# Three reorderings in the attention pipeline of a vision layer

**Profile.** The page is one execution under the profiler, slowest core; times in us unless marked ns, Lnnn a source line. Parts: engine busy times, 40 slices in busy tenths (PEclk is TensorE's granted clock), DMA queues, the critical chain, the costliest instruction groups (busy, mean ns, idle before and its releaser), DMA issues. The chain is left out here.

```text
span 1533.4 us, 55898 instructions
## 1 busy us (share of the span) xinstructions
PE 1436.7 (94%) x16430; PEld 1189.4 (78%) x16430; DVE 1148.9 (75%) x3477; ACT 1176.0 (77%) x2882; POOL 997.2 (65%) x1619
## 2 busy tenths in 40 slices
PE   4799999999999999999999999999999985888897
PEld 3688888888888888888888888888888853777775
DVE  1477777777777777777777777777777754999996
ACT  0378888888888888888888888888888863888886
POOL 4666666666666666666666666666666413999995
PEclk8799999999999999999999999999999985899999
DMA  7667666666666666666666666667666301343442
GB/s 174 140 131 145 140 137 141 141 142 139 138 138 139 140 140 140 140 139 138 142 142 141 138 139 138 139 140 140 140 140 138 76 5 51 103 115 112 115 114 75
DMA packets 258263, 196.32 MB, mean 128 GB/s; under 512 B 25584, under 2 KB 257648, under 8 KB 258224
## 3 DMA queue, kind: packets, MB, share of 16 engines
q1 hardware_dynamic: 257936, 195.44, 60.6%
q10 hardware_dynamic: 288, 0.39, 0.1%
HBM read 91.79 MB, written 26.08 MB: 77 GB/s over the span
## 5 line engine op out<-in xcount | busy, mean ns | idle before, releaser
L515 DVE TENSOR_REDUCE rmax<-bank 98x2 f32<-98x392 f32 x1024 | 527.5, 557 | 108.2 <-PE bank L658 99.8
L406 ACT ACTIVATE probs<-two_banks 98x392 f32<-98x392 f32 x1024 | 476.9, 492 | 8.1 <-PE two_banks L666 7.9
L319 POOL COPY xcol<-xin 96x392 f32<-96x392 f32 x512 | 426.5, 862 | 19.2 <-DMA xin<-in_x 11.4
L701 PE MATMUL bank<-xstep,w_embed 128*128 128x196 f32 x1536 | 348.1, 350 | 9.9 <-DMA xstep<-xcol 9.9
L658 PE MATMUL bank<-kT,qT 64*98 64x196 f32 x2048 | 310.7, 271 | 7.1 <-ACT probs L406 3.5
L666 PE MATMUL two_banks<-qT,kT 64*98 64x196 f32 x2048 | 306.5, 274 | 1.7 <-ACT probs L406 1.6
L658 PEld LDWEIGHTS bank<-kT,qT 64*98 64x98 f32 x2048 | 222.5, 161 | 92.1 <-issue 52.9
L701 PEld LDWEIGHTS bank<-xstep,w_embed 128*128 128x128 f32 x1536 | 247.3, 192 | 23.8 <-issue 8.3
L666 PEld LDWEIGHTS two_banks<-qT,kT 64*98 64x98 f32 x2048 | 215.8, 162 | 5.2 <-ACT probs L406 2.9
L639 PE MATMUL bank<-probs,vpad 98*32 98x196 f32 x4096 | 201.5, 338 | 1.0
L328 POOL TENSOR_TENSOR kst<-xn,kst 98x256 fp32r<-98x256 f32 x128 | 94.2, 736 | 164.7 <-ACT kst L392 164.7
(11 more groups left out here) (102 smaller groups left out, 2637.6 us busy)
## 6 DMA issues: line engine op xcount, KB each, us to landing
xin<-in_x SPq DMA_DIRECT2D x384, 196.0 KB, 3.4
xstep<-xcol SPq DMA_DIRECT2D x768, 98.0 KB, 2.8
h_spill<-hT SPq DMA_DIRECT2D x128, 98.0 KB, 1.8
hin<-h_spill SPq DMA_DIRECT2D x64, 196.0 KB, 2.4
out<-fin SPq DMA_DIRECT2D x64, 196.0 KB
qT<-mT SPq DMA_DIRECT2D x128, 6.1 KB
oT<-in_L_tok_w SPq DMA_DIRECT2D x1, 384.0 KB, 3.7
oT<-in_L_attn_wo SPq DMA_DIRECT2D x1, 256.0 KB, 3.2
```

Of the source, the lines that this page charges most:

```text
L319: pool.tensor_copy(xcol[a.place % 2][:, per * j:per * j + per, :], columns[:, per * j:per * j + per, :]).then_inc(gathered, 1)
L406: nc.scalar.activation(buffer(t, u // 2)[:, e::2, :], P_SC[e][0:HALF, 0:2 * TOK], ACT.Exp)\
L515: nc.vector.reduce_max(rmax[a.place % 2][:, it, first:first + 2], P_MAX[u % 2][0:HALF, 0:2 * TOK].rearrange("p (q j) -> p q j", q=2), AX.X)\
L701: i = nc.tensor.matmul(P_EMB[:, 0:TOK].rearrange("p (f i) -> p f i", f=SPLIT), w_embed[:, step, :], xstep[a.place % 2][:, c, :, col:col + ...
```

**Old kernel.**

| what | value |
|---|---|
| median of 3 runs | 1538.01 us (1533.52 to 1539.15) |
| the profiled execution: time, span | 1535.22 us, 1533.4 us |
| busy share of the span: PE, PEld | 94%, 78% |
| busy share: DVE, ACT, POOL | 75%, 77%, 65% |
| 900 us of the first phase (200 to 1100 us) | 96 periods, 9.4 us each; PE busy 891.49 us, PEld 743.49, ACT 728.56, DVE 685.64, POOL 586.54; granted clock 1.00 |
| ahead of L658 (scores, maxima) in the 900 us | PEld idle 63.1 us |
| ahead of L715 (the shift's turn) in the 900 us | PEld idle 21.9 us |

**Reference program.**

```python
patches = img.reshape(B, C, Hp, p, Wp, p).transpose(0, 2, 4, 1, 3, 5).reshape(B, S, C * p * p)
h = jnp.einsum('bsk,ek->bse', patches, w) + b
...
q = jnp.einsum('bphc,hec->bhpe', xg, wq)
k = jnp.einsum('bphc,hec->bhpe', xg, wk)
v = jnp.einsum('bphc,hec->bhpe', xg, wv)
dots = jnp.einsum('bhie,bhje->bhij', q, k) * SCALE
attn = jax.nn.softmax(dots, axis=-1)
out = jnp.einsum('bhij,bhje->bhie', attn, v)
out = out.transpose(0, 2, 1, 3).reshape(b, p, h * e)
out = jnp.einsum('bpi,di->bpd', out, wo)
mean = out.mean(axis=(0, 1))
var = out.var(axis=(0, 1))
```

**Change tried.** Three orders are changed, the work itself is not. On TensorE the projection of image t-1 goes ahead of the last half of the embedding of t+5, and ScalarE copies it out ahead of the embedding. On ScalarE the first two exponentials go ahead of the keys' hi parts. On TensorE the turn of the weighted values goes ahead of the first key turn.

```diff
@@ ScalarE
-                    if stacked.exists():
-                        hi_parts(stacked, xn[stacked.place % 2], xn_ready, kst, k_turned, 1, khi_ready)
                     if t.exists():
                         exp_unit(t, 0)
                         exp_unit(t, 1)
+                    if stacked.exists():
+                        hi_parts(stacked, xn[stacked.place % 2], xn_ready, kst, k_turned, 1, khi_ready)
...
                     if t.exists():
                         exp_unit(t, 7)
+                    if behind.exists():
+                        act.wait_ge(projected, behind.total(1, 1))
+                        if behind.fixed and behind.index == 0:
+                            act.wait_ge(ffn_saved, 32)
+                        nc.scalar.activation(oT[:, bass.ds(behind.index * TOK, TOK)], P_MIX[:, 0:TOK],
+                                             ACT.Copy).then_inc(o_ready, 1)
                     if fresh.exists():
                         act.wait_ge(embedded, fresh.total(1, 1))
...
-                    if behind.exists():
-                        act.wait_ge(projected, behind.total(1, 1))
-                        if behind.fixed and behind.index == 0:
-                            act.wait_ge(ffn_saved, 32)
-                        nc.scalar.activation(oT[:, bass.ds(behind.index * TOK, TOK)], P_MIX[:, 0:TOK],
-                                             ACT.Copy).then_inc(o_ready, 1)
@@ TensorE
                     both_scores(t, 1)
+                    if behind.exists():
+                        turn_weighted(behind)
                     if stacked.exists():
                         pe.wait_ge(kst_ready, stacked.total(1, 1))
...
                         turn_stack(kst, 0, k_turned)
-                    if behind.exists():
-                        turn_weighted(behind)
...
                     both_scores(t, 3)
+                    if behind.exists():
+                        project(behind)
                     if fresh.exists():
                         embed(fresh, 3, 3)
-                    if behind.exists():
-                        project(behind)
```

**Outcome.** Slower: a run takes 2.5% more time than it did.

The changed kernel took 1575.35 us (median of 4 runs, 1571.96 to 1576.86), the kernel before 1537.18 us beside it. The ratio is 1.0252, with a 95% interval of 1.0233 to 1.027: slower by about 38 us.

What follows compares the result with a forecast made beforehand. TensorE was taken to bound the phase, each gap paid in about 128 periods. +0.2 - 0.15 - 0.25 + 0.35 gave +0.15 us, less perhaps 0.1: +0.05 us per period, some 6 us in all; 1543 us, range 1520 to 1561.

Steps and rivals of the forecast that it cites:

- The projection gets a new wait of 0.2 us.: TensorE, projection behind the fourth quarter's scores: it needs the last copy of the queries, a new gap of about 0.2 us.
- The shift's turn gives back 0.15 us.: TensorE, shift's turn: the copy to oT no longer stands behind the copy to hT, about 0.15 us back of 0.28.
- The second quarter's scores lose a wait of 0.31 us, 0.25 us of it really.: TensorE, second quarter's scores: with two exponentials first on ScalarE, the 0.31 us wait goes, about 0.25 us really gained.
- 0.35 us is given back at the value turn: TensorE, after the second quarter's scores: earlier scores leave it idle until the copy to ysb has ended, roughly 0.35 us lost.
- The earlier copy to ysb is worth 0.1 us more.: ScalarE: a shorter stretch ahead of the weighting brings ysb and the key and query copies earlier, worth perhaps 0.1 us.
- The lo parts come 0.8 us later, still ahead of their turn.: GpSimd: the keys' lo parts come 0.8 us later through ScalarE's reordering, still ahead of their turn; no cost in the sum.
- the trade between the two exponentials and the value turn: Second quarter's scores and value turn: about 0.25 us gained by the exponentials, roughly 0.35 us given back awaiting ysb.

**Why the prediction was wrong.**

Some names first. The *weighting* is the matmuls of the exponentials with the values. ScalarE copies its result out of PSUM (the *copy to ysb*), and TensorE turns that copy (the *value turn*, `turn_weighted`). The *key turns* are the two `turn_stack(kst, ...)`, the *key copies* take their results out of PSUM on ScalarE, and the keys' *lo parts* are made by GpSimd.

The prediction was 1543 us, with 1561 us as its upper bound; the kernel took 1575.35. The main cause of the loss is the value turn ahead of the first key turn: **alone on the kernel before, it took 1569.96 us, a ratio of 1.0224 (1.0188 to 1.026) out of the 1.0252 measured for the whole change.** The value turn waits for the copy to ysb, which cannot start before the weighting has ended. Once the first key turn stands behind it, the chain copy to ysb, value turn, first key turn, first key copy, second key turn, third quarter's scores sets the period. Before, the first key turn ran while that copy was still under way and had 0.30 us to spare, and ScalarE's own queue led from the copy to ysb to the first key copy in 1.30 us; with the new order it is 1.58 us. Two kernels show the chain: with one of the embedding's six steps put into the idle time ahead of the value turn the kernel took 1590.07 us, worse, and the gap reappeared ahead of the second key turn; with only half of the weighted values copied to ysb, in 0.34 instead of 0.50 us, the changed kernel fell to 1552.57 us, 0.16 us per period.

Point by point:

- *The projection gets a new wait of 0.2 us.* Right. The way from the fourth quarter's scores to the next period grew from 2.06 to 2.24 us.
- *The shift's turn gives back 0.15 us.* Right: 0.17 us, still there at the copy to ysb. With the projection's move alone the kernel took 1537.71 us (ratio 1.0008, 0.999 to 1.0027), so these two cancel.
- *The second quarter's scores lose a wait of 0.31 us, 0.25 us of it really.* Wrong, and the largest error of the sum: 0.25 us was counted, nothing came. The gap is 0.31 us after too, and with the two exponentials moved alone the kernel took 1536.36 us (ratio 1.0005, 0.9994 to 1.0016). By the rows, this gap is the time in which the weighting's matmuls run out. In the trace of before they were busy from 608.88 to 610.41 (a modelled end), the exponentials ended at 610.11, and the first load of the scores is at 610.35 (rows below the list). The profile put the idle time down to them because theirs was the semaphore that came last.
- *0.35 us is given back at the value turn, as scores that start earlier leave TensorE idle until the copy to ysb has ended.* Right in that it costs time, and near in size, 0.28 us, but in part by luck. With the value turn's move alone the scores did not start earlier (2.37 us into the period, as before), and the loss was 0.28 us all the same. By the prediction's reasoning the cost would then have been smaller by about the 0.25 us that the scores did not gain. It priced TensorE's idle time; what costs is that the key copy and the second key turn are carried along.
- *The earlier copy to ysb is worth 0.1 us more.* Wrong: it is the shift's 0.17 us once again, counted twice. Everything outside the stretch from the copy to ysb to the first key copy takes 8.11 us after and 8.10 before.
- *The lo parts come 0.8 us later, still ahead of their turn.* Right for the whole change, where the copy to ysb hides them: the lo parts started 0.61 us later in the period. With the value turn put back and the other two parts kept, the kernel took 1547.26 us (ratio 1.0082), and the first key turn waited for them in every period, 0.25 us in the one read. So the parts do not add up: 1.0224 for one, 1.0082 for the other two together, 1.0252 for all.

The rows of before around the wait of the second quarter's scores (start us, length us, engine, line, work, [idle before]):

```profile
608.88 1.53 PE L639 MATMUL bank<-probs,vpad 98*32 98x196 f32 x32
...
609.25 0.86 ACT L406 ACTIVATE probs<-two_banks 98x392 f32<-98x392 f32 x2
...
610.35 0.16 PEld L658 LDWEIGHTS bank<-kT,qT 64*98 64x98 f32 x1 [0.31 <-ACT probs L406]
```

With what was measured the sum is +0.18 - 0.17 + 0.28 = +0.29 us per period, 37 us over 128 periods. The prediction's sum was +0.05 us. It held 0.35 us of gains that did not come, the 0.25 us at the scores and the 0.1 us counted twice, and its other three terms were together 0.11 us dearer than measured. The step that failed is thus the trade between the two exponentials and the value turn, put at -0.25 + 0.35 = +0.10 us and measured at 0 + 0.28 us.

The Trainium skill, in "Perfetto Trace Analysis", section "Optimization Strategy", advises to find the gaps between slices on the engine being optimized and then the semaphore that blocks it. This case agrees for the gap ahead of the value turn, where the copy to ysb was the right answer, and shows the limit of it ahead of the scores: a semaphore was named, its wait was removed, and the gap stayed at 0.31 us.

**What to carry to other kernels.**

Before a "wait" on TensorE is counted as a gain, look whether the matmuls ahead of it were still running when the weight loads paused; where they ended as the next load began, moving the releaser earlier gained nothing here. When two pieces of one engine change places, compare their inputs: the one whose input comes last belongs second, as long as another engine waits for the other. And follow the moved piece to the next engine: its delay minus the slack of the one that reads it is what the period paid here (0.58 less 0.30 us), and filling the idle time with other work bought nothing, since the chain set the period. A saving early in a period is to be counted once.

**What the runs showed of the hardware.**

The pause of weight loads between the weighting (98 rows by 32 columns) and the scores (64 rows by 98) was 0.31 us in all eight kernels, whether the probabilities came early or late. In the trace of after, the two groups around it (engine, work, start and length):

```profile
607.85 1.15 PEld L639 LDWEIGHTS bank<-probs,vpad 98*32 98x32 f32 x32
607.85 1.53 PE L639 MATMUL bank<-probs,vpad 98*32 98x196 f32 x32
```

The loads end at 609.00, the matmuls at 609.38, and the next load comes at 609.31. The same holds wherever TensorE goes over to or from the small tiles of the scores or of the weighting. Over about 25 periods of each of the eight traces, the first load of the next group then comes at the earliest 0.08 us before the modelled end of the matmuls ahead of it. Between groups of larger tiles (98 or 128 rows by 128 or 98 columns: turns, embedding, projection) it comes 0.12 to 0.33 us before that end, unless another engine's result holds it longer. Both kinds stand in this stretch of after, projection, embedding, scores:

```profile
605.63 0.57 PE L748 MATMUL bank<-ynT,w_out 128*128 128x196 f32 x2
...
605.87 1.02 PEld L701 LDWEIGHTS bank<-xstep,w_embed 128*128 128x128 f32 x6
...
606.03 1.16 PE L701 MATMUL bank<-xstep,w_embed 128*128 128x196 f32 x6
...
607.12 0.16 PEld L658 LDWEIGHTS bank<-kT,qT 64*98 64x98 f32 x1 [0.23 <-issue]
```

The embedding's first load is at 605.87, 0.33 us before the projection's matmuls end (606.20). The scores' first load is at 607.12, 0.07 us before the embedding's matmuls end (607.19). So in these traces the loads ran ahead of the matmuls between the larger tiles and did not at a change to or from the small ones; no run was made that changes a tile's shape alone.

The Trainium skill, in "TensorE: Matmul & The Clock Gate", section "Part 3: Packing small matmuls — row/col tiling", says that weight loads overlap matmuls in flight only where the row group differs; in the same section it says that a load into the background weight buffer is pulled ahead as well. The first sentence alone does not fit these rows: projection and embedding both use all 128 rows, and they overlap for 0.33 us.
